# Layer norm of the feed-forward stage: token layout with batch-norm statistics instead of matmul sums

**Profile.** How to read it: one execution, slowest core, us unless ns; L and a number is a source line. 1 busy time by engine, 2 the same in 40 slices (tenths; PEclk the granted TensorE clock), 3 DMA queues, 4 the chain that set the end, 5 groups by cost and what they waited for, 6 DMA issues and landing times. The chain is left out here.

```text
span 1283.4 us, 21337 instructions
## 1 busy us (share of the span) xinstructions
PE 983.0 (77%) x5943; PEld 692.3 (54%) x6001; DVE 853.5 (66%) x1916; ACT 604.6 (47%) x1745; POOL 639.0 (50%) x616
## 2 busy tenths in 40 slices
PE   7233203999456665789999997898799999996997
PEld 5011002999445554456666665554466666664553
DVE  6677702777544444598888874565688888873565
ACT  3221200444122222287777775333387777774332
POOL 1677765344477774366666652010466666642000
PEclk9556555999755555699999999898799999998999
DMA  9951113878221211232222220000332222210000
GB/s 269 252 166 50 48 48 96 219 249 247 93 53 53 52 52 38 70 75 67 67 67 67 67 55 2 1 0 9 87 75 67 65 67 67 67 32 1 17 25 25
DMA packets 107434, 100.30 MB, mean 78 GB/s; under 512 B 29666, under 2 KB 78028, under 8 KB 107340
## 3 DMA queue, kind: packets, MB, share of 16 engines
q1 hardware_dynamic: 99004, 82.18, 24.1%
q0 software_dynamic: 8192, 16.76, 4.6%
q10 hardware_dynamic: 144, 0.25, 0.1%
HBM read 33.94 MB, written 31.65 MB: 51 GB/s over the span
## 5 line engine op out<-in xcount | busy, mean ns | idle before, releaser
L1267 ACT ACTIVATE at_pr<-at_p_s,at_bias,at_sc 128x128 f32<-128x128 f32 x512 | 227.1, 461 | 1.6 <-DVE at_bias L1402 1.6
L1035 POOL TENSOR_TENSOR at_pr<-at_pr,at_rinv 128x512 f32<-128x512 f32 x128 | 138.9, 1086 | 160.9 <-DVE at_rinv L1410 160.7
L301 POOL DMA_INDIRECT xbuf<-ds_x1tok,ds_dest x128 | 131.4, 1027 | 74.6 <-issue 40.3
L786 POOL DMA_INDIRECT rc_rows<-obuf,r_ix x128 | 124.7, 974 | 48.4 <-issue 38.7
L1029 POOL TENSOR_TENSOR at_kT<-at_kT,at_t 128x512 f32<-128x512 f32 x64 | 82.0, 1281 | 69.3 <-DMA at_t<-at_ut 66.0
L1330 DVE TENSOR_TENSOR at_ut<-at_ring,r_tab 128x512 f32<-128x512 f32 x128 | 88.0, 688 | 35.5 <-ACT at_sq L1236 27.7
L1236 ACT ACTIVATE at_sq<-at_ring 128x512 f32<-128x512 f32 x128 | 76.6, 599 | 74.1 <-PE at_ring L1080 71.5
L1267 ACT ACTIVATION_READ_ACCUMULATOR at_pr<-at_p_s,at_bias,at_sc 128x1 f32 x512 | 107.4, 210 | 0.0
L1278 ACT ACTIVATE at_prT<-at_p_t 128x512 f32<-128x512 f32 x128 | 77.1, 602 | 60.2 <-PE at_p_o L1159 40.8
L893 ACT ACTIVATE rc_hr<-rc_p_w,r_bias 128x32 f32<-128x32 f32 x128 | 36.7, 287 | 141.6 <-PE rc_p_w L876 141.6
L876 PE MATMUL rc_p_w<-rc_hr,r_Wh 128*128 128x32 f32 x254 | 71.1, 374 | 24.7 <-ACT rc_hr L893 24.7
(11 more groups left out here) (220 smaller groups left out, 2425.6 us busy)
## 6 DMA issues: line engine op xcount, KB each, us to landing
at_t<-at_ut SPq DMA_DIRECT2D x512, 64.0 KB, 2.0
xbuf<-ds_zero SPq DMA_DIRECT2D x5, 2048.0 KB, 17.4
ex_xe<-xbuf SPq DMA_DIRECT2D x32, 320.0 KB, 3.1
obuf<-ex_oe SPq DMA_DIRECT2D x32, 320.0 KB, 2.3
ex_we<-in_L_ffn_w SPq DMA_DIRECT2D x96, 64.0 KB, 2.6
ds_xtok<-in_x SPq DMA_DIRECT2D x4, 512.0 KB, 6.2
xbuf<-ds_x1tok,ds_dest POOLq DMA_INDIRECT x128
r_xc<-in_x SPq DMA_DIRECT2D x4, 512.0 KB
```

The lines of the kernel that those rows point to most:

```text
L301: pool.indirect_dma_start(xbuf, bass.IndirectOffsetOnAxis(ap=dest[:, b, k:k + 1], axis=0), x1tok[:, b, :], None, bounds_check=SLOTS - 1, o ...
L786: pool.indirect_dma_start(rows[:, u, k, :], None, obuf, bass.IndirectOffsetOnAxis(ap=r.ix[:, c, k:k + 1], axis=0)).then_inc(s_g[u], 16)
L1035: pool.tensor_tensor(pr[:, b % 2, j, :, :], pr[:, b % 2, j, :, :], rinv[:, b % 2, j, :, None].to_broadcast([N, 4, N]), ALU.mult).then_inc( ...
L1267: e = act.activation(pr[:, b % 2, j, c, :], p_s[half(b, j) % 3][:, 128 * c:128 * c + 128], ACT.Exp, scale=sc8[:, g % 2, u, j, c:c + 1], bi ...
```

**Starting point.**

- median of three runs: 1283.9 us (1281.82 to 1284.12)
- profiled execution, its own time: 1285.22 us
- span of the profiled execution: 1283.4 us
- mean granted TensorE clock over the span: 0.836
- busy share PE / DVE / ACT / POOL: 77% / 66% / 47% / 50%
- feed-forward, layer 0: 799.7 us to about 889 us
- feed-forward, layer 1: 1176.9 us to the end
- tile to tile, layer 0 (829.24 to 839.18): 9.94 us
- tile to tile, layer 1 (1199.64 to 1268.51, six tiles): 11.48 us

**Task.**

```python
h = shift_token(x)          # the upper 64 features come from the token before
mu = h.mean(-1, keepdims=True)
var = h.var(-1, keepdims=True)
h = (h - mu) / jnp.sqrt(var + 1e-05) * lg + lb
h = h @ w1 + b1             # 128 -> 2 * 341
a, g = jnp.split(h, 2, axis=-1)
h = a * jax.nn.gelu(g, approximate=False)
x = x + h @ w2 + b2
```

**Modification.** The matmul sums are replaced. Four transposes bring the tile to token layout in PSUM (`tokens`). VectorE takes mean and variance there with `bn_stats` and `bn_aggr`, adds the epsilon, and after the power on GpSimd subtracts the mean and scales, per sequence (`moments`, `normal`). Four transposes bring it back to feature layout in PSUM (`back`); ScalarE writes the high part (`high`) and VectorE the low part (`low`). The loop over pairs of tiles is written out on all engines. Matmuls of the hidden layer and the second projection, gelu, product and residual stay.

```diff
         @block.gpsimd
...
-                    wait(pool, s_diag, j)
-                    pool.tensor_tensor(rs[:, :], vs[:, :], minus_half[:, :], ALU.pow).then_inc(s_rs, 1)
-
-            turns(pool, TURNS, turn)
+                    wait(pool, s_ht, j - 1)
+                    pool.tensor_tensor(rs[:, u, :], vs[:, u, :], minus_half[:, :], ALU.pow).then_inc(s_rs, 1)
+
+            for i in range(TURNS):
+                turn(i)
 
         @block.tensor
         def _(pe):
-            def center(j):
-                wait(pe, s_hn, j)
-                pe.matmul(p_c[:, :], cm[:, 0:128], xl[:, bass.ds(4 * j, 4), 0:N],
-                          start=True, stop=True).then_inc(s_cen, 1)
-
-            def variance(j):
-
-                wait(pe, s_sq, j + 1)
-                wait(pe, s_rstd, j)
-                for q in range(4):
-                    m = pe.matmul(p_v[:, q:q + 1], sq[:, 128 * q:128 * q + 128], cm[:, 128:129], start=True, stop=True)
-                m.then_inc(s_var, 1)
-
-            def broadcast(j):
-
-                wait(pe, s_diag, j + 1)
-                pe.matmul(p_v[:, :], ones, diag[:, :, :].rearrange("p b n -> p (b n)"), start=True, stop=True).then_inc(s_bc, 1)
+            def tokens(j):
+                wait(pe, s_ht, j)
+                for b in range(4):
+                    t = pe.transpose(p_t[:, b, :], xl[:, 4 * j + b, 0:N], ident)
+                t.then_inc(s_tok, 1)
+
+            def back(j, u):
+                wait(pe, s_ht, j + 1)
+                wait(pe, s_hl, j)
+                for b in range(4):
+                    t = pe.transpose(p_n[:, 128 * b:128 * b + 128], ht[:, u, b, :], ident)
+                t.then_inc(s_back, 1)
...
             def turn(i):
                 for u in range(2):
                     j = 2 * i + u
                     hidden(j, u, 1)
-                    if here(j + 1):
-                        variance(j + 1)
                     hidden(j, u, 2)
                     wait(pe, s_x, j)
                     for c, (lo, hi) in enumerate(FCHUNKS):
                         wait(pe, s_hm, 3 * j + c + 1)
                         m = pe.matmul(p_d[:, :], w2[0:hi - lo, c, :], hm[0:hi - lo, c, :], start=(c == 0), stop=(c == 2))
                         if c == 0 and here(j + 1):
-                            broadcast(j + 1)
+                            back(j + 1, (u + 1) % 2)
                     m.then_inc(s_d, 1)
+                    if here(j + 2):
+                        tokens(j + 2)
                     if here(j + 1):
-                        wait(pe, s_hh, j + 2)
                         hidden(j + 1, (u + 1) % 2, 0)
-                    if here(j + 2):
-                        center(j + 2)
...
         @block.scalar
         def _(act):
-            def squares(j):
-                wait(act, s_cen, j + 1)
-                wait(act, s_var, j)
-                act.activation(sq[:, :], p_c[:, :], ACT.Square).then_inc(s_sq, 1)
-
-            def copy_rstd(j):
-                wait(act, s_bc, j + 1)
-                wait(act, s_hn, j)
-                act.activation(rstd[:, :], p_v[:, :], ACT.Copy).then_inc(s_rstd, 1)
+            def high(j, u):
+                wait(act, s_back, j + 1)
+                wait(act, s_w1, 3 * (j - 1))
+                act.activation(hn_high[:, u, :], p_n[:, :], ACT.Copy).then_inc(s_hh, 1)
...
                     gelu(j, u, 1)
                     gelu(j, u, 2)
                     if here(j + 1):
-                        copy_rstd(j + 1)
+                        high(j + 1, (u + 1) % 2)
                         gelu(j + 1, (u + 1) % 2, 0)
-                    if here(j + 2):
-                        squares(j + 2)
...
         @block.vector
         def _(dve):
-            def deviation(j):
-                wait(dve, s_var, j + 1)
-                wait(dve, s_rs, j)
-                dve.tensor_scalar(vs[:, :], p_v[:, 0:4], 1e-5, None, ALU.add).then_inc(s_vs, 1)
-
-            def spread(j):
+            def moments(j, u):
+                wait(dve, s_tok, j + 1)
+                for b in range(4):
+                    dve.bn_stats(stats[:, u, b, :], p_t[:, b, :]).then_inc(s_st, 1)
+                wait(dve, s_st, 4 * j + 4)
+                for b in range(4):
+                    dve.bn_aggr(mv[:, u, b, :], stats[:, u, b, :]).then_inc(s_mv, 1)
+                wait(dve, s_mv, 4 * j + 4)
+                wait(dve, s_rs, j - 1)
+                dve.tensor_scalar(vs[:, u, :], mv[:, u, :, 1], 1e-5, None, ALU.add).then_inc(s_vs, 1)
+
+            def normal(j, u):
                 wait(dve, s_rs, j + 1)
-                wait(dve, s_bc, j)
-                dve.tensor_tensor(diag[:, :, :], ident[:, None, :].to_broadcast([N, 4, N]),
-                                  rs[:, :, None].to_broadcast([N, 4, N]), ALU.mult).then_inc(s_diag, 1)
-
-            def normal(j, u):
-                wait(dve, s_rstd, j + 1)
-
+                wait(dve, s_back, j - 1)
+                for b in range(4):
+                    ins = dve.tensor_scalar(ht[:, u, b, :], p_t[:, b, :], mv[:, u, b, 0:1], rs[:, u, b:b + 1],
+                                            ALU.subtract, ALU.mult)
+                ins.then_inc(s_ht, 1)
+
+            def low(j, u):
+                wait(dve, s_back, j + 1)
+                wait(dve, s_hh, j + 1)
                 wait(dve, s_w1, 3 * (j - 1))
-                dve.tensor_tensor(hn_high[:, u, :], p_c[:, :], rstd[:, :], ALU.mult).then_inc(s_hh, 1)
-                wait(dve, s_hl, j)
-                dve.tensor_tensor(hn[:, :], p_c[:, :], rstd[:, :], ALU.mult).then_inc(s_hn, 1)
-                wait(dve, s_hh, j + 1)
-                wait(dve, s_hn, j + 1)
-                dve.tensor_tensor(hn_low[:, u, :], hn[:, :], hn_high[:, u, :], ALU.subtract).then_inc(s_hl, 1)
+                dve.tensor_tensor(hn_low[:, u, :], p_n[:, :], hn_high[:, u, :], ALU.subtract).then_inc(s_hl, 1)
...
                     if here(j + 1):
-                        deviation(j + 1)
+                        moments(j + 1, (u + 1) % 2)
                     gate(j, u, 1)
                     if here(j + 1):
-                        spread(j + 1)
+                        normal(j + 1, (u + 1) % 2)
                     gate(j, u, 2)
                     if here(j + 1):
-                        normal(j + 1, (u + 1) % 2)
+                        low(j + 1, (u + 1) % 2)
                     wait(dve, s_d, j + 1)
```

More of the change, by code:

```diff
@@ L1484, in ffn_phase @@
         kit = Kit(nc, ctx, f"ff{layer}")
-        ident, ones, cm = r.ident, r.ones, r.cm
+        ident = r.ident
         w_high, w_low = r.w1g_high[:, layer, :], r.w1g_low[:, layer, :]
@@ L1488, in ffn_phase @@
         minus_half = kit.sb("minus_half", [128, 4])
[L1489 to L1492, removed]
+        stats, mv = kit.sb("stats", [N, 2, 4, 6]), kit.sb("mv", [N, 2, 4, 2])
+        vs, rs = kit.sb("vs", [N, 2, 4]), kit.sb("rs", [N, 2, 4])
+        ht = kit.sb("ht", [N, 2, 4, D])
         hn_high, hn_low = kit.sb("hn_high", [D, 2, 512], F32R), kit.sb("hn_low", [D, 2, 512], F32R)
@@ L1495, in ffn_phase @@
         res, ot = kit.sb("res", [D, 2, 512]), kit.sb("ot", [N, 2, 4, D])
-        p_c, p_v = kit.ps("p_c", [128, 512]), kit.ps("p_v", [128, 512])
+        p_t, p_n = kit.ps("p_t", [N, 4, D]), kit.ps("p_n", [D, 512])
         p_a = [kit.ps(f"p_a{i}", [128, 512]) for i in range(2)]
@@ L1499, in ffn_phase @@
         p_d, p_r = kit.ps("p_d", [128, 512]), kit.ps("p_r", [128, 512])
[L1500 to L1503, removed]
+        (s_mh, s_tok, s_st, s_mv, s_vs, s_rs, s_ht, s_back, s_hh, s_hl, s_w1, s_gelu, s_hm, s_d, s_x, s_res, s_r,
+         s_ot) = (kit.sem(n) for n in (
+             "mh", "tok", "st", "mv", "vs", "rs", "ht", "back", "hh", "hl", "w1", "gelu", "hm", "d", "x", "res", "r", "ot"))
         s_out = [kit.sem(f"out{u}") for u in range(2)]
@@ L1520, in turn @@
                         sp.dma_start(ov[bass.ds(j, 1)].rearrange("o n b d -> n (o b) d"), ot[:, u, :, :]).then_inc(s_out[u], 16)
-                turns(sp, TURNS, turn)
+                for i in range(TURNS):
+                    turn(i)
                 for u in range(2):
@@ L1564, in hidden @@
                 wait(pe, s_gelu, n - 1)
+                wait(pe, s_hh, j + 1)
                 outs = ((p_g[s][0:hi - lo, :], slice(HID + lo, HID + hi)), (p_a[s][0:hi - lo, :], slice(lo, hi)))
@@ L1572, in hidden @@
                 m.then_inc(s_w1, 1)
[L1574 to L1577, removed]
+            tokens(0)
+            back(0, 0)
+            tokens(1)
             hidden(0, 0, 0)
-            center(1)
             def turn(i):
@@ L1605, in turn @@
                         t.then_inc(s_r, 1)
-            turns(pe, TURNS, turn)
+            for i in range(TURNS):
+                turn(i)
         @block.scalar
         def _(act):
-            def squares(j):
-                wait(act, s_cen, j + 1)
-                wait(act, s_var, j)
-                act.activation(sq[:, :], p_c[:, :], ACT.Square).then_inc(s_sq, 1)
```

(31 more changed lines are left out.)

**After the run.** The kernel now needs 1.6% less time.

The changed kernel takes 1264.39 us (median of four runs, 1261.44 to 1264.9) against 1284.01 us, a ratio of 0.9842 with a 95% interval of 0.9819 to 0.9865. It is faster, by more than was forecast: 19.6 us where the prediction had 11.

The account below looks back on a forecast made before the run. It took TensorE to bound layer 0 and a ring through projection, residual and store layer 1, then one new ring of about 10.2 us in both. Layer 0 +2, layer 1 -9, openings -4: -11, to 1273 us, range 1264 to 1285.

Parts of the forecast that it names:

- faster, and mostly in layer 1: Both feed-forward layers: -1.25 us a tile, about -9, in layer 1; about +2 in layer 0; chance of faster 0.78.
- in layer 0 TensorE is the limit: Layer 0 before the change: a tile takes 9.94 us with TensorE nearly always busy; afterwards TensorE stops being the limit.
- the new ring: Changed kernel, per tile: projection's end through product, moments, power, scaling, transposes back and last projection chunks, about 10.2 us.
- the sign in layer 0: Layer 0 was forecast slower per tile: +0.25 us a tile, about +2 over seven tiles.
- projection's end to first product's end: First term of the changed kernel's tile time: 3.5 us.
- moments: VectorE's statistics and aggregations in the changed tile: 1.9 us, at 0.29 us per 128x128 instruction.
- power with its hand-offs: Term of the changed kernel's tile time, between moments and scaling: 1.4 us.
- scaling: VectorE's four scalings in the changed kernel's tile: 1.1 us.
- last two projection chunks: Last term of the changed kernel's tile time, after the transposes back: 1.7 us.
- the same ring in both layers: About 10.2 us in both: layer 1's residual and addition hide the same time as layer 0's hidden chunk and gelu.
- the openings: Serial start of each feed-forward layer: loses about 2 us, so -4 in all.
- The slower case: VectorE statistics cost twice the estimate and idling TensorE gets the lower clock: 12.3 us a tile, 1302 us; slower 0.15.

**Why the prediction was right in its direction, and wrong in its mechanism for layer 0 and in its size.**

**The main cause.** In the kernel before, the layer norm lay on the ring that set the time of a tile, in both feed-forward layers. A ring is a chain of steps, each starting when the one before it ends, that leads from one tile to the same step of the next. In layer 0 it went through variance matmuls, epsilon, power on GpSimd, diagonal, broadcast matmul, copy on ScalarE and VectorE passes to the next tile's first hidden chunk, and behind that on TensorE through the centring and the second chunk to the next variance. In layer 1 the residual, the second addition and the store's transposes stood between the VectorE passes and the second chunk. One more ScalarE copy of 0.49 us in that chain lengthened the tile by 0.49 us on average in both layers (9.82 to 10.31 us and 11.48 to 11.97 us) and the kernel by 0.53% (0.33% to 0.73%), though ScalarE idles for most of a tile there and no other engine got work. That puts the copy on the ring by experiment; the other links are read from the trace, where each row starts as the one before it ends. The change replaces the chain: the mean and variance of a tile are taken from transposes made well ahead, and the way back is a transpose and one copy. The tile falls from 9.82 to 9.69 us in layer 0 and from 11.48 to 9.93 us in layer 1 (means of six tiles). The written-out loops have a small part in that, 0.05 and 0.16 us a tile when they alone are changed, but nothing that can be measured in the kernel's time: a ratio of 0.9995 (0.9984 to 1.0007).

Counted by the starts of the VectorE pass that writes a tile's low part, the two stages change as follows, in us:

| stretch | before | after | difference | forecast |
|---|---|---|---|---|
| layer 0, start to the first low part | 9.2 | 6.7 | -2.5 | -2 |
| layer 0, seven tiles from there | 70.9 | 67.9 | -3.0 | +2 |
| layer 0, from the last low part to the end | 9.7 | 10.6 | +0.9 | 0 |
| layer 1, start to the first low part | 9.6 | 6.7 | -2.9 | -2 |
| layer 1, seven tiles from there | 79.8 | 69.3 | -10.5 | -9 |
| layer 1, from the last low part to the end | 17.1 | 17.1 | 0.0 | 0 |

That is 18.0 us less, of the 19.6 us measured, where the forecast was 11.

**Right: faster, and mostly in layer 1.** The prediction said that VectorE's passes hold the residual back there, and that the ring shortens when they go. With two such passes put back into the changed kernel, layer 1's tile grew by 0.75 us, half of what the change had taken off, and layer 0's not at all. What the prediction left out is that these passes themselves waited for the norm: in the tile at 1230 us VectorE stood still 0.90 us for the copy on ScalarE, and the projection was done 0.95 us before the residual could start. So the old ring ran through the norm, and not through the projection's end.

**Wrong: in layer 0 TensorE is the limit.** It was 97 to 100% busy in the stretches of 10 us from 816 to 886 us, and the prediction took this for the bound. One of these stretches in the kernel before (stretch, its length, then busy us and count for PE, PEld, DVE, ACT and POOL, the granted clock, and the DMA's share and GB/s):

```profile
836.00:846.00 10.00, 9.96 (x38) 5.79 (x37) 6.68 (x11) 3.25 (x5) 1.17 (x2) 1.00 0.00 0
```

The extra copy, which gave TensorE no work, lengthened every tile all the same. So the time of the chain was the bound; TensorE's third chunk and projections merely lay beside it, with waits of under 1 us. The reverse holds too: the old variance matmuls, put back into the changed kernel, left its time where it was (1264.11 us), since TensorE now waits 1.41 us a tile in layer 0 and 0.60 us in layer 1 for the scaling.

**Wrong: the terms of the new ring, and with them the sign in layer 0.** The prediction gave 10.2 us a tile and +2 us for that layer; it is 9.69 us. By the timeline: projection's end to first product's end 3.35 us (3.5 forecast), moments 1.51 (1.9, and they start 0.08 us before the product's end), power with its hand-offs 1.12 (1.4), scaling 1.37 (1.1), transposes back 0.54 (0.6), last two projection chunks 1.88 (1.7). The moments were the worst: each 128x128 statistic was counted at its full 0.29 us, but four in a row take 0.88 us, and four aggregations 0.38 us. In all 0.5 us a tile, 3.6 us over seven tiles. The old tile was mis-sized as well: 9.94 us is the longer of two kinds that alternate with the turns of the loop, and the mean is 9.82 us.

The first tile of layer 0 was taken to be like the others. It gives 2.2 of the 3.0 us (11.95 us before, 9.75 us after), and the six others together 0.8 us. Over that tile the mean granted clock of TensorE was 0.79 before (808.9 to 820.9 us) and 0.86 after (802.7 to 812.4 us), against 1.00, the upper of its two levels, in the tile that follows in either kernel. The centring matmuls of the kernel before took 1.91 us in the first tile and 1.02 us in the second. So part of layer 0's gain may be the clock's at its start; no run sets it apart from the ring's.

The Trainium skill, VectorE: DVE Perf Modes, in its section on the TRN2 errata, gives (N+151)/0.96 ns for an fp32 tensor_tensor add, checked at N of 512 and 2048; carried to N=128, that is an estimate of 291 ns. The trace comes close for other single instructions of that size, a 128x128 copy of 291 ns in the kernel before and a statistic of 285 ns on average after. It is no price for each one of a run, in which a further statistic added 0.20 us.

**Wrong: the same ring in both layers.** In layer 1 the new ring goes from the residual and the second addition through the store's transposes, a hidden chunk, its gelu and product to the scaling. The scaling follows the product without a wait, so statistics and power are off the path. The tile is 9.93 us instead of 10.2, another 1.9 us over seven.

**Wrong by a little: the openings.** They were put at 2 us less for each layer; up to the first low part they are 2.5 and 2.9 us shorter. They vary between executions: in the kernel before with only its loops written out, the opening of layer 0 took 10.0 us where the kernel before took 9.2.

**The slower case did not come.** It had statistics at twice the estimate and TensorE at the lower clock for its idling. In the stretches of 10 us from 816 to 866 and from 1187 to 1237 us of the changed kernel the granted clock is 1.00, the upper of the two levels, with TensorE 82 to 86% busy.

What stays open: the last 1.6 us between the stages' 18.0 us and the difference of the medians, and the 0.9 us that the end of layer 0 grew. Stages with the same code scatter by more than that, the start of the first feed-forward layer by 4 us over seven profiles. Open too is why the two passes put back into the changed kernel made its median 8.2 us longer, where its two feed-forward stages grew by 4.3 us.

**What to carry to other kernels.**

An engine that is busy nearly all the time need not be the limit: follow one tile from a step to the same step of the next tile, and if each row begins when another engine's ends, that ring is the bound, and shortening any link on it pays, whatever the engine. A cheap test is to put a useless instruction on an idle engine into the suspected chain; if the tile grows by its full length, the chain is the ring. Price short instructions in a row by the time of the row, not by one of them.

**What the runs showed of the hardware.**

Independent VectorE instructions overlap: four BATCH_NORM_STATS2 of 128x128 from PSUM took 0.88 us, one 0.285 us on average; four aggregations took 0.38 us, one 0.157 us. The scaling with two per-partition operands is dearer, 0.403 us for one of 128x128 and 1.37 us for four. And a second set of four aggregations, behind the first, moved the next dependent instruction by only 0.14 us; it started 0.09 us before the first set had ended.
